# A cross-attention and feed-forward kernel: the last two y tiles of the first batch turned by TensorE transposes in place of DMA

### What does this kernel compute?

```python
def xattn(u, ctx, Wq, bq, Wk, bk):
    query = einsum('bnc,dc->bnd', ctx, Wq) + bq
    key   = einsum('bnc,dc->bnd', ctx, Wk) + bk
    attention = softmax(einsum('bnd,bmd->bnm', query, key), axis=-1)
    return einsum('bln,bmn->blm', u, attention)

def ffn(y, W_up, W_down, W_gate, W_expert):
    rw = softmax(top_k(einsum('bsd,ed->bse', y, W_gate), 2)[0], axis=-1)
    shared = relu(y @ W_up.T) @ W_down.T
    return shared + sum(rw, axis=-1, keepdims=True) * (y @ W_expert)

x = x + xattn(layernorm(x), ctx, Wq, bq, Wk, bk)
x = x + ffn(layernorm(x), W_up, W_down, W_gate, W_expert)
```

### Which lines change?

`TURNED_Y` goes from 2 to 4. TensorE transposes y tiles 2 and 3 of batch 0 too, after the expert products of tiles 0 and 1; ScalarE writes their high parts into yT from the bank and VectorE their residues. The two DMA transposes of batch 0 are gone, and with them the copies into y_hl. On ScalarE the exponential `exps(1, 1)` stands ahead of the high part of tile 3; on VectorE the maxima of batch 1 are placed anew around the residues. The gates of batch 0 wait for the residues in place of the DMA. Batches 1 to 3 stay as they were.

```diff
--- before.py
+++ after.py
@@ -171,7 +171,7 @@
 
         gate_bank = big[3]
 
-        TURNED_Y = 2
+        TURNED_Y = LT
 
         def nth_sent(b, t):
             return b * LT + t + 1 - TURNED_Y
@@ -216,7 +216,7 @@
             def turn_y(b):
                 if b >= 1:
                     sp.wait_ge(expert_ready, b * LT)
-                for t in range(LT) if b >= 1 else range(TURNED_Y, LT):
+                for t in range(LT):
                     sp.wait_ge(y_split, nth_sent(b, t))
                     sp.dma_start_transpose(yT[:, :, t * P:(t + 1) * P], y_hl[:, t, :]).then_inc(yT_in[t], 16)
 
@@ -238,7 +238,8 @@
             load_xT(1)
             sp.dma_start(wdown[:], WdownT).then_inc(wdown_in, 16)
             for b in range(B - 1):
-                turn_y(b)
+                if b >= 1:
+                    turn_y(b)
                 load_x(b + 1)
                 if b + 2 < B:
                     load_ctx(b + 2)
@@ -337,7 +338,7 @@
 
                 pe.wait_ge(y_ready, t + 1)
                 for k in range(KT):
-                    mm = pe.transpose(low(t)[:, k * P:(k + 1) * P], y[:, t, k * P:(k + 1) * P], identity[:])
+                    mm = pe.transpose(low(t)[:, k * P:(k + 1) * P], y[:, t % 2, k * P:(k + 1) * P], identity[:])
                 mm.then_inc(y_turned, 1)
 
             def mix_product(t, cols):
@@ -377,7 +378,10 @@
                     pe.wait_ge(wgate_split, 1)
                 pe.wait_ge(x2_ready, b * LT + LT)
 
-                pe.wait_ge(yT_in[LT - 1], times_sent(b, LT - 1) * 16)
+                if b == 0:
+                    pe.wait_ge(y_turned_split, LT)
+                else:
+                    pe.wait_ge(yT_in[LT - 1], b * 16)
                 for t in range(LT):
                     rows = slice(t * P, t * P + P)
                     g = gate_bank[:, t * 2 * E:(t + 1) * 2 * E]
@@ -446,7 +450,11 @@
             energies(1, (0, 1, 2))
             turn_y_first(1)
             energies(1, (3,))
-            expert(0, (0, 1, 2))
+            expert(0, (0,))
+            turn_y_first(2)
+            expert(0, (1,))
+            turn_y_first(3)
+            expert(0, (2,))
             gates(0)
             up(0)
             expert(0, (3,))
@@ -599,10 +607,11 @@
             norm(0, 1)
             y_turned_high(1)
             norm(0, 2)
-            y_high(0, 2)
             exps(1, 0)
+            y_turned_high(2)
             norm(0, 3)
-            y_high(0, 3)
+            exps(1, 1)
+            y_turned_high(3)
             for b in range(B):
                 if b + 1 < B:
                     if b >= 1:
@@ -616,7 +625,7 @@
                         exps(b + 1, 0)
                         norm(b, 3)
                         y_high(b, 3)
-                    for m in range(1, KT):
+                    for m in range(2 if b == 0 else 1, KT):
                         exps(b + 1, m)
                     for m in range(KT):
                         attn_high(b + 1, m)
@@ -819,10 +828,16 @@
                     residual(b, 3)
                 if b + 1 < B:
                     maxima(b + 1, 0)
-                    y_low(b, 2)
-                    maxima(b + 1, 1)
-                    maxima(b + 1, 2)
-                    y_low(b, 3)
+                    if b == 0:
+                        maxima(b + 1, 1)
+                        y_turned_low(2)
+                        maxima(b + 1, 2)
+                        y_turned_low(3)
+                    else:
+                        y_low(b, 2)
+                        maxima(b + 1, 1)
+                        maxima(b + 1, 2)
+                        y_low(b, 3)
                     maxima(b + 1, 3)
                     if b == 0:
                         weight_low(wup_hi_ready, wup_lo, wup, wup_hi, wup_split)
```

### Where does the old version spend its time?

One profiled execution on the slowest core, in us unless ns is written; L12 is line 12 of the kernel. 1 busy time (PEld: TensorE's weight loads), 2 busy tenths in 40 slices (PEclk: granted clock), 3 DMA queues, 4 the chain that ended last, 5 costly groups with the idle time before them and its releaser, 6 DMA issues.

```text
span 206.5 us, 3053 instructions
## 1 busy us (share of the span) xinstructions
PE 199.2 (96%) x1141; PEld 98.3 (48%) x1141; DVE 126.3 (61%) x285; ACT 87.5 (42%) x147; POOL 67.9 (33%) x79
## 2 busy tenths in 40 slices
PE   7799999999799999999999999999999999999994
PEld 2348965444244444454444444454444444544443
DVE  2677999867922488678622478778733575072322
ACT  2479947499100073887200082896200338022000
POOL 1589798729550123006260032204320312000000
PEclk9999999999999999999999999999999999999999
DMA  5998300798332122599712123397002053500022
GB/s 178 392 424 325 160 2 5 153 332 127 102 154 102 51 54 51 105 311 173 228 47 102 54 42 63 72 280 156 3 0 102 5 99 59 149 0 0 3 102 102
DMA packets 32511, 25.12 MB, mean 122 GB/s; under 512 B 28272, under 2 KB 28528, under 8 KB 31088
## 3 DMA queue, kind: packets, MB, share of 16 engines
q1 hardware_dynamic: 32496, 24.93, 42.7%
HBM read 13.91 MB, written 4.19 MB: 88 GB/s over the span
## 4 chain that ended last, share of the span: by engine, by line
PE 80%; DVE 12%; ACT 3%; DMA 2%; issue 1%; SPq 0%; DVEq 0%
PE big L260 25%; PE big L262 25%; PE big L261 24%; DMA wqk<-in_WqkT 2%; DVE wup_lo L727 1%; DVE stats L706 1%; DVE x L703 1%; ACT attn L519 1%; DVE hT_lo L764 1%; DVE row_max L652 1%; DVE stats L684 1%; PE big L333 1%; ACT x L546 1%; ACT wdown_hi L569 1%; PE big L418 1%
## 5 line engine op out<-in xcount | busy, mean ns | idle before, releaser
L528 ACT ACTIVATE y<-x,shift,rstd 128x512 f32<-128x512 f32 x16 | 13.0, 813 | 64.9 <-POOL shift L892 64.8
L262 PE MATMUL big<-attnT,xT_lo 128*128 128x512 f16 (+2 forms) x96 | 28.1, 308 | 0.0
L261 PE MATMUL big<-attnT,xT_hi 128*128 128x512 f16 (+2 forms) x96 | 28.1, 308 | 0.0
L260 PE MATMUL big<-attnT,xT_hi 128*128 128x512 f16 (+2 forms) x96 | 28.1, 308 | 0.0
L890 POOL TENSOR_TENSOR rstd<-var,minus_half 128x1 f32<-128x1 f32 x16 | 9.9, 618 | 54.0 <-DVE var L710 54.0
L771 DVE SCALAR_TENSOR_TENSOR base<-big,base 128x512 f32<-128x512 f32 (+1 forms) x17 | 11.2, 659 | 25.8 <-PE big L262 25.8
L260 PE MATMUL big<-wdown_hi,hT_hi 128*128 128x512 f16 (+1 forms) x68 | 24.9, 366 | 1.4 <-DVE hT_lo L764 1.4
L878 POOL TENSOR_TENSOR xT_lo<-xT_sb,xT_hi 128x1024 f16<-128x1024 f32 x8 | 16.9, 2135 | 24.6 <-ACT xT_hi L487 23.9
L261 PE MATMUL big<-wdown_lo,hT_hi 128*128 128x512 f16 (+1 forms) x68 | 24.9, 366 | 0.0
L262 PE MATMUL big<-wdown_hi,hT_lo 128*128 128x512 f16 (+1 forms) x68 | 24.9, 366 | 0.0
L260 PE MATMUL big<-wexp_hi,yT 128*128 128x512 f16 x64 | 24.3, 379 | 0.4 <-DMA yT<-y_hl 0.4
(11 more groups left out here) (117 smaller groups left out, 336.1 us busy)
## 6 DMA issues: line engine op xcount, KB each, us to landing
xT_sb<-in_xT SPq DMA_DIRECT2D x4, 1024.0 KB, 4.8
x_sb<-in_x SPq DMA_DIRECT2D x4, 1024.0 KB, 5.7
out<-base SPq DMA_DIRECT2D x15, 256.0 KB, 2.5
ctx_sb<-in_ctxT SPq DMA_DIRECT2D x4, 512.0 KB, 6.1
wexp<-in_Wexpert SPq DMA_DIRECT2D x1, 1024.0 KB, 12.0
wup<-in_WupT SPq DMA_DIRECT2D x1, 1024.0 KB, 13.1
wdown<-in_WdownT SPq DMA_DIRECT2D x1, 1024.0 KB, 8.1
wqk<-in_WqkT SPq DMA_DIRECT2D x1, 256.0 KB, 3.9
```

The source lines that it names most:

```text
L260: pe.matmul(bank_out, lhs_hi(k), rhs_hi(k), start=(k == 0), stop=False)
L261: pe.matmul(bank_out, lhs_hi(k), rhs_lo(k), start=False, stop=False)
L262: mm = pe.matmul(bank_out, lhs_lo(k), rhs_hi(k), start=False, stop=(k == n - 1))
L528: nc.scalar.activation(y[:, t % 2, :], x2[:, t, :], ACT.Identity, bias=shift2[:, b, t:t + 1], scale=rstd2[:, b, t:t + 1]).then_inc(y_ready, 1)
```

### What were the times without the change?

| | |
|---|---|
| median of 3 runs | 208.54 us (208.25 to 208.75) |
| the profiled execution's own time | 208.68 us |
| its span in the profile | 206.5 us |
| PE (TensorE matmul) busy | 199.2 us, 96% |
| DVE (VectorE) busy | 126.3 us, 61% |
| ACT (ScalarE) busy | 87.5 us, 42% |
| POOL (GpSimd) busy | 67.9 us, 33% |
| granted TensorE clock | 0.998 of full |

### What did the forecast say?

The prediction took TensorE to bound the kernel, with a 2.9 us shift of VectorE's list delaying the down products and overlapping waits not adding: 208.5 + 2.9 - 0 = 211.4 us, range 210.8 to 211.9.

### Did it help?

Run time went up by 1.4%.

The kernel after took 211.29 us (median of 6 runs, 210.39 to 212.45) against 208.55 us (208.15 to 208.75) for the kernel before in the same job: ratio 1.0138, 95% interval 1.0109 to 1.0166. It is slower by 2.7 us. The profiled execution took 212.04 us with a span of 210.2 us; the one before took 208.68 us with a span of 206.5 us. The times of the kernel after fall into two groups, three from 210.39 to 210.54 and three from 212.04 to 212.45. The mean granted TensorE clock of an execution differs too: it was 1.000 of full in the three of the lower group and in the profiled one at 212.04, and 0.992 in the two at 212.29 and 212.45.

The account below looks back on a forecast made before the run.

Parts of the forecast that it names:

- TensorE's added work: TensorE's own list, batch 0: two more transposes of about 0.43 us each, +0.86; net +0.3 with the DMA wait gone.
- the lost DMA wait: TensorE's 0.38 us wait for the DMA transpose of y tile 2 goes; with the pipeline refill it was 0.54.
- the later wait for VectorE: Batch 0, TensorE ahead of the down products: 1.42 us for the last relu residue; waits were to overlap instead of adding.
- the chain had no slack: ScalarE and VectorE run back to back from scaled attention to the last relu residue; down products start at 58.8, not 55.90.
- strongest way to the other side: ScalarE and VectorE close the gaps (2.33 us idle ahead of the attention) and absorb VectorE's shift: 208.5 us; no chance given.
- The shift of 2.9 us: VectorE behind tile 3's residue: wup_lo starts at 40.5, not 37.62; row_scale, the down products and everything after move 2.9 later.
- the up products would wait: TensorE, batch 0: the up products, due at 41.7, wait for wup_lo until about 43.4.

### Why was the prediction right, and where its sum was lucky?

**The main cause.** The kernel got 2.7 us slower, 211.29 against 208.55 us, and 2.5 us of that arise in one stretch of the first batch. The change makes VectorE's in-order list wait for TensorE. The float16 residue of y tile 3 can be taken only when TensorE has transposed that tile, behind two expert products of 2.59 us each; behind the residue stand a maximum, the residue of the up weights (`wup_lo`) and the sums that release the attention of the next batch. From there ScalarE and VectorE work in a chain up to the last relu residue, which releases the down products. The distance from the first y transpose to the start of the down products is 29.65 us, against 27.18 before: +2.47 us. With only the order on VectorE and ScalarE put right and all four tiles still turned on TensorE, the distance was 27.32 us and the kernel took 208.20 us, against 208.43 for the kernel before; with only `wup_lo` moved into VectorE's gaps it was 28.18 us and 209.34 us.

**That TensorE's added work would not count by itself** was right. The forecast priced the transposes of two more tiles at +0.86 and the lost DMA wait at -0.54, and let both vanish in the later wait for VectorE. The eight extra transposes alone, added to the kernel before, took 208.37 against 208.43 us, and the wait ahead of the down products shrank from 1.42 to 1.10. TensorE busy for 96% of the span did not mean that a matmul more was time more: at this place the engine waits behind it anyway.

**That the chain had no slack** was right as far as it goes: from the start of the scaled attention to the start of the down products 15.05 us passed before (40.85 to 55.90) and 15.05 after (44.62 to 59.67). The forecast's strongest way to the other side, that ScalarE and VectorE close their gaps and the time stays at 208.5, did not happen; ScalarE's idle time ahead of the attention only went from 2.33 to 1.92.

**The shift of 2.9 us** was too large by 0.4. The step that was mis-sized is the one that carried the old 2.90 us of `wup_lo` over. The new one took 2.48 us. One of the old four pieces had lasted 1.10 us and the others 0.68, while GpSimd scaled the down weights (33.59 to 40.26); after the shift `wup_lo` started at 41.80, behind the end of that scaling at 41.10, and all four took 0.68. In every profile the pieces that took longer, 1.04 to 1.12 us, lay inside GpSimd's scaling. By place, the transpose of tile 3 was forecast 9.1 us behind the first one (37.85 - 28.72) and came 9.13 behind (39.15 - 30.02), and `wup_lo` was forecast 11.8 behind and came 11.78 behind. Only its length was off. That the up products would wait was right, by 1.22 us where 1.7 was forecast, for the most part for the same reason.

**The total** of 211.4 against 211.29 us is closer than the reasons are, and that is luck. The 211.29 is the middle between two groups of executions, 210.39 to 210.54 and 212.04 to 212.45, and none of the changed kernel's ten executions lay nearer to it than 0.35 us. The forecast was too high for the lower group: by the 0.4 us above, and by the time outside the profiled span, which it took as unchanged. That time was 1.80 to 1.90 us in the 30 executions of the three kernels without DMA transposes in batch 0, and 1.77 to 2.36, with a median of 2.09, in 35 of the two kernels with them, so about 0.25 less; no run tried why. The sum 208.5 + 2.47 - 0.07 - 0.25 = 210.65 is where the lower group is (210.39 to 210.94, five of ten).

What lifted the median were the other five executions, at 212.04 to 212.45, and the forecast had nothing of them. They are of two kinds. The one at 212.04 was profiled: its clock was at full, its distance was the usual 29.65 us, and the opening, which the change does not touch, was late by 1.1 us against a second profiled execution of the same kernel, which took 210.94 us. The other four ran at a mean granted TensorE clock of 0.992; none of them was profiled, so where the clock was low is not known. The same was seen with `wup_lo` moved: the four of its ten executions that took 210.71 to 210.80 had 0.990 to 0.992, the six at 208.99 to 209.34 had 0.998 to 1.000. No execution of the other kernels was below 0.998: none of 25 of the kernel before, of ten with the eight transposes alone, of ten with the full re-ordering. What sets the two kernels with such executions apart in their profiles is the wait ahead of the down products, 2.10 to 2.21 us against 1.10 to 1.42. That this longer wait brings the low clock about, so that the change costs a second time in some executions, fits these counts and is not shown.

### What carries over to other kernels?

Before a transfer is replaced by work on the busiest engine, look at what stands behind its consumer in the other engines' lists, not only at the price of the work: a helper engine that runs in order inherits the position of the operation it now waits for. Then re-order that list so that what feeds the critical chain stands ahead of the new wait, and what is needed late stands behind it. And lay two traces on each other at a fixed instruction close to the change before durations are compared, or a late opening is read as an effect. When the times of a kernel fall into groups, read the granted clock of every execution first: a profile from one group says nothing of a group that was not profiled.

### What did the runs show of the hardware?

- VectorE and GpSimd can slow each other down. While GpSimd scaled the down weights, one piece of `wup_lo` took 1.10 us in place of 0.68 in the kernel before, and one of its two y residues, which read two operands from SBUF (one float32, one float16), took 0.93 in place of 0.68; the other three pieces and the other residue were not slowed, though GpSimd was scaling beside them too. GpSimd's last scaling instruction took 1.91 us there in place of 1.49. With the full re-ordering two pieces took 1.12 and 1.04 us and all GpSimd's scaling instructions kept 1.49 to 1.50, so the price is not always paid by both. The changed kernel's y residues, which read one operand from PSUM and one from SBUF, stayed at 0.69 beside the same scaling. The Trainium skill, "SBUF — State Buffer", section "Who interferes with whom", says that a VectorE instruction with two inputs in SBUF contends with a GpSimd instruction that reads SBUF and one with at most one, outside the modes that use both ports, does not. These rows agree in that only operations of the first kind were hit; they also show that most of that kind were not.
- Four float32 transposes of 128 x 128 in a row keep TensorE for 0.43 to 0.44 us until its next matmul begins (31.16 to 31.59 before, 32.45 to 32.89 and 39.15 to 39.59 after), at a granted clock of full speed.
- The time between the profiled span and the execution's own time was not a constant of the chip: 1.80 to 1.90 us in 30 executions of three kernels, 1.77 to 2.36 with a median of 2.09 in 35 of two others.
- Eight of 65 executions had a mean granted TensorE clock of 0.990 to 0.992. They took 1.3 to 2.1 us longer than those of the same kernel at 0.998 or more, leaving out the one with the late opening. The 0.998 of the profile before cost nothing: there the clock was at half (1.2 GHz) only in the last 0.8 us of the span, behind TensorE's last matmul.
